# First self attention of a decoder: scores in bands of 48 keys, probabilities applied to x before the output weights

### What is the reference?

```python
def _L0_attn_ref(x, wq, wk, wv, wo, q_norm_w, k_norm_w):   # 8 heads of 128, WINDOW = 16
    xq = _rms_norm(x @ wq, q_norm_w, EPS)                  # norm over all 1024 columns
    xk = _rms_norm(x @ wk, k_norm_w, EPS)
    xv = x @ wv
    ...
    rel = pos[None, :] - pos[:, None]
    bias = slopes[:, None, None] * rel.astype(jnp.float32)
    invalid = (rel > 0) | (rel < -WINDOW)                  # a query sees itself and 16 keys before
    bias = jnp.where(invalid[None, :, :], NEG, bias)
    scores = jnp.einsum('bhqd,bhkd->bhqk', q, k) * scale + bias[None]
    probs = jax.nn.softmax(scores, axis=-1)
    y = jnp.einsum('bhqk,bhkd->bhqd', probs, v)
    y = y.transpose(0, 2, 1, 3).reshape(Bx, Tx, N_HEADS * HEAD_DIM)
    return y @ wo

x = _layernorm(x + _L0_attn_ref(x, ...))
x = _layernorm(x + _L0_xattn_ref(x, fside_BxSxS_0, ctx_1024, ctx_1024, ...))  # fside_BxSxS_0: (64, 128, 128)
x = _layernorm(x + _L0_ffn_ref(x, ...))                    # 8 experts, top 2, and a shared one
x = _layernorm(x + _L1_attn_ref(x, ...))
x = _layernorm(x + _L1_xattn_ref(x, ctx_1024, ...))        # ctx_1024: (64, 120, 128)
x = _layernorm(x + _L1_ffn_ref(x, ...))
```

### What does the change do?

The first self attention gets a function of its own, `attend_window`. For each group of 32 queries it computes the scores of only 48 keys (16 before the group and its own 32): 32 matmuls per sequence, each with 32 columns of weights, whose outputs lie in four partition groups of 32. Masks, exponentials and scaling work on 48 keys a head instead of 128, heads lie 64 columns apart, and two heads share one transpose, so 4 transposes replace 8. U = x N is gone. In its place the probabilities are applied to x (8 matmuls, 48 rows each, the two heads of a transpose in rows 0 and 64, x rows of each group loaded a second time into `near` by four further DMAs per sequence), and the result Y is copied to SBUF and multiplied by N, 8 matmuls summed over heads. The scaling of the probabilities is two tensor_tensor instructions instead of eight tensor_scalar. The output of a sequence comes one pipeline step later than before.

```diff
-    K.alibi = K.sb("alibi", [P, WH * P])
+    K.alibi = K.sb("alibi", [P, WH * 48])
...
+def attend_window(K, D, tag, x_dram, out_dram, nseq):
+    nc = K.nc
+    ring = 4
+    GROUPS, KEYS, PLACE = 4, 48, 64
+    BEFORE = KEYS - 32
+    M, N = K.Mself, K.Nself
+    last_gain = P ** -0.5
+    scores = [K.S[0][:, 0:512], K.S[0][:, 512:1024]]
+    xM_bank = [K.S[1][:, 0:512], K.S[1][:, 512:1024]]
+    turns, inputs = K.W[0], K.W[1]
+    Y_bank = [K.W[2], K.W[3]]
...
+        near = [sb(f"near{i}", [P, GROUPS, P]) for i in range(ring)]
+        sT = [sb(f"sT{i}", [P, 2 * (P + BEFORE)]) for i in range(ring)]
+        pT = [sb(f"pT{i}", [P, 4 * P]) for i in range(2)]
+        Y = [sb(f"Y{i}", [P, 2, 4 * P]) for i in range(2)]
...
+        span = (-5, 12, (nseq - 5) // ring * ring, nseq + 6)
+        CLEARED = 4 * ring
+        head = lambda t, h: t[:, h * PLACE:h * PLACE + KEYS]
+        heads = lambda t: t[:, 0:WH * PLACE].rearrange("p (h k) -> p h k", k=PLACE)[:, :, 0:KEYS]
+        group = lambda g: slice(32 * g, 32 * g + 32)
...
+                    if l.live:
+                        if not looped(l) and l.n == 0:
+                            sp.wait_ge(cleared, CLEARED)
+                        need(sp, Y_ps, (l - 4).done(2))
+                        own = x_dram[l.n].rearrange("(g k) d -> k g d", k=32)
+                        for at in (0, PLACE):
+                            sp.dma_start(near[l.slot][at + BEFORE:at + KEYS, :, :], own).then_inc(near_in[l.slot], 16)
+                            sp.dma_start(near[l.slot][at:at + BEFORE, 1:GROUPS, :],
+                                         own[32 - BEFORE:32, 0:GROUPS - 1, :]).then_inc(near_in[l.slot], 16)
...
+            def _(pe):
+                pe.wait_ge(cleared, CLEARED)
+                def step(c):
+                    t, m, g, b, a, o = c - 3, c + 1, c + 2, c, c + 3, c - 4
+                    if t.live:
+                        need(pe, squared, m.done(2) if m.live else nseq * 2)
+                        need(pe, pT_sb, (t - 1).done())
+                        for n in range(4):
+                            if n % 2 == 0:
+                                need(pe, weighed, t.done(2, 1 + n // 2))
+                            last = pe.transpose(turns[:, n * P:(n + 1) * P], pr[t.slot][:, n * P:(n + 1) * P], K.ident[:])
+                        last.then_inc(pT_ps, 1)
+                    if m.live:
+                        need(pe, sT_sb, m.done())
+                        for half in range(2):
+                            need(pe, xM_sb, (m - 1).done(2, half + 1))
+                            for j in range(4):
+                                h = 4 * half + j
+                                last = pe.matmul(xM_bank[half][:, j * P:(j + 1) * P], M[:, h * P:(h + 1) * P],
+                                                 sT[m.slot][:, 0:P], start=True, stop=True)
+                            last.then_inc(xM_ps, 1)
+                    if g.live:
+                        need(pe, xT_sb, g.done())
+                        if t.live:
+                            need(pe, pT_sb, t.done())
+                        else:
+                            need(pe, squared, (g - 1).done(2))
+                        pe.matmul(turns[:, 0:2 * P], xT[g.slot][:], K.Gram[:], start=True, stop=True).then_inc(gram_ps, 1)
+                    if b.live:
+                        need(pe, xM_sb, b.done(2))
+                        need(pe, biased, (b - 2).done())
+                        for h in range(WH):
+                            for i in range(GROUPS):
+                                last = pe.matmul(head(scores[b.slot % 2], h)[group(i), :],
+                                                 xM[b.slot % 2][:, h * P + 32 * i:h * P + 32 * i + 32],
+                                                 sT[b.slot][:, P + 32 * i:P + 32 * i + KEYS],
+                                                 start=True, stop=True)
+                                if h == WH - 1:
+                                    last.then_inc(S_ps, 1)
+                    if (a - 1).live:
+                        need(pe, xT_sb, (a - 1).done())
+                    if (g - 1).live:
+                        need(pe, sT_sb, (g - 1).done())
+                    if (o - 1).live:
+                        need(pe, summed, (o - 1).done())
+                    if o.live:
+                        need(pe, Y_sb, o.done(2))
+                        for h in range(WH):
+                            last = pe.matmul(inputs[:, 3 * P:4 * P], Y[o.slot % 2][:, h % 2, (h // 2) * P:(h // 2 + 1) * P],
+                                             N[:, h * P:(h + 1) * P], start=(h == 0), stop=(h == WH - 1))
+                        last.then_inc(out_ps, 1)
+                    if g.live:
+                        need(pe, scaled, g.done(2))
+                        pe.transpose(inputs[:, P:2 * P], xs[g.slot % 2][:, 0:P], K.ident[:])
+                        pe.transpose(inputs[:, 2 * P:3 * P], xs[g.slot % 2][:, P:2 * P], K.ident[:]).then_inc(sT_ps, 1)
+                    if a.live:
+                        need(pe, x_in[a.slot], a.landed())
+                        pe.transpose(inputs[:, 0:P], x[a.slot][:], K.ident[:]).then_inc(xT_ps, 1)
+                    if t.live:
+                        need(pe, pT_sb, t.done())
+                        need(pe, near_in[t.slot], t.p * 64 + 64)
+                        need(pe, Y_sb, (t - 1).done(2))
+                        for i in range(GROUPS):
+                            for k in range(2):
+                                rows = slice(PLACE * k, PLACE * k + KEYS)
+                                last = pe.matmul(Y_bank[k].rearrange("p (n q) -> p n q", n=4)[:, :, group(i)],
+                                                 near[t.slot][rows, i, :],
+                                                 pT[t.slot % 2][rows, :].rearrange("p (n q) -> p n q", n=4)[:, :, group(i)],
+                                                 start=True, stop=True)
+                                if i == GROUPS - 1:
+                                    last.then_inc(Y_ps, 1)
+                pipeline(pe, step, ring, nseq, *span)
+            def _(act):
+                def copy_Y(o, k):
+                    if o.live:
+                        need(act, out_ps, (o - 2).done())
+                        need(act, Y_ps, o.done(2, k + 1))
+                        act.copy(Y[o.slot % 2][:, k, :], Y_bank[k]).then_inc(Y_sb, 1)
+                def copy_xM(m, half):
+                    if m.live:
+                        need(act, xM_ps, m.done(2, half + 1))
+                        need(act, S_ps, (m - 2).done(GROUPS))
+                        act.copy(xM[m.slot % 2][:, 512 * half:512 * half + 512], xM_bank[half]).then_inc(xM_sb, 1)
+                def exps(e, some):
+                    if e.live:
+                        if some[0] == 0:
+                            need(act, inverted, (e - 4).done())
+                            need(act, maxed, e.done())
+                        for h in some:
+                            last = act.activation(head(pr[e.slot], h), head(pr[e.slot], h), ACT.Exp,
+                                                  bias=nmax[e.slot % 2][:, h:h + 1], accum_out=tot[e.slot][:, h:h + 1])
+                        if some[-1] == WH - 1:
+                            last.then_inc(exped, 1)
+                def step(c):
+                    m, e, o = c + 1, c - 1, c - 4
+                    copy_Y(o, 0)
+                    copy_Y(o, 1)
+                    exps(e, range(0, 1))
+                    copy_xM(m, 0)
+                    exps(e, range(1, 3))
+                    copy_xM(m, 1)
+                    exps(e, range(3, WH))
+                pipeline(act, step, ring, nseq, *span)
+            def _(dve):
+                for i in range(ring):
+                    dve.memset(sT[i][:, P:P + BEFORE], 0.0).then_inc(cleared, 1)
+                    dve.memset(pr[i][:, 0:WH * PLACE].rearrange("p (h k) -> p h k", k=PLACE)[:, :, KEYS:], 0.0).then_inc(cleared, 1)
+                    for at in (0, PLACE):
+                        dve.memset(near[i][at:at + BEFORE, 0, :], 0.0).then_inc(cleared, 1)
+                def step(c):
+                    t, n, g, b, r, a, o = c - 3, c - 5, c + 2, c, c - 2, c + 3, c - 4
+                    if n.live:
+                        need(dve, counted, n.done())
+                    if t.live:
+                        need(dve, Y_ps, (t - 2).done(2))
+                        need(dve, pT_ps, t.done())
+                        dve.tensor_copy(pT[t.slot % 2][:], turns[:]).then_inc(pT_sb, 1)
+                    if n.live:
+                        dve.bn_aggr(mv[n.slot % 2][:], stats[n.slot % 2][:]).then_inc(meaned, 1)
+                    if r.live:
+                        need(dve, exped, r.done())
+                        need(dve, weighed, (r - 4).done(2))
+                        dve.reciprocal(inv[r.slot][:], tot[r.slot][:]).then_inc(inverted, 1)
```

(170 more changed lines are left out.)

### What does the profiler show before the change?

The page is one execution under the profiler, slowest core; times in us unless marked ns, Lnnn a source line. Parts: engine busy times, 40 slices in busy tenths (PEclk is TensorE's granted clock), DMA queues, the critical chain, the costliest instruction groups (busy, mean ns, idle before and its releaser), DMA issues. The chain is left out here.

```text
span 3204.3 us, 88723 instructions
## 1 busy us (share of the span) xinstructions
PE 2850.8 (89%) x26256; PEld 2336.8 (73%) x26383; DVE 2216.2 (69%) x6122; ACT 1785.0 (56%) x6327; POOL 1511.7 (47%) x3745
## 2 busy tenths in 40 slices
PE   2499999979999999978888969999999899999995
PEld 2388888866666666648667758888888688888884
DVE  1277777756666666656333459999998488888887
ACT  1265556644555555531456647777777466666663
POOL 0144444442333333317675458777777244444442
PEclk7799999988999999989999989999999899999997
DMA  9200000001111111103332211111110100000000
GB/s 220 26 23 22 22 22 23 23 26 32 38 38 37 37 36 36 32 24 89 80 78 72 64 49 44 41 44 42 41 44 27 29 27 26 26 23 26 26 20 11
DMA packets 244002, 131.80 MB, mean 41 GB/s; under 512 B 47904, under 2 KB 237728, under 8 KB 243872
## 3 DMA queue, kind: packets, MB, share of 16 engines
q1 hardware_dynamic: 235168, 112.22, 13.9%
q0 software_dynamic: 8704, 17.97, 1.7%
HBM read 73.34 MB, written 48.51 MB: 38 GB/s over the span
## 5 line engine op out<-in xcount | busy, mean ns | idle before, releaser
L1096 ACT ACTIVATE pr<-psS,small 128x128 f32<-128x128 f32 x1024 | 364.9, 386 | 183.9 <-DVE small L1186 166.7
L1503 ACT ACTIVATE pr<-psT 120x512 f32<-120x512 f32 (+1 forms) x512 | 278.0, 595 | 279.2 <-PE psT L1409 279.2
L835 POOL TENSOR_SCALAR pr<-pr,small 128x128 f32<-128x128 f32 (+1 forms) x1024 | 359.6, 373 | 34.5 <-DVE small L778 28.3
L1249 POOL TENSOR_SCALAR self_Qx<-self_qk,headmask 128x128 f32<-128x128 f32 x1024 | 370.3, 387 | 0.0
L1548 DVE TENSOR_REDUCE small<-psS 128x4 f32<-128x992 f32 x256 | 303.3, 1185 | 92.5 <-PE psS L1413 92.3
L1399 PE MATMUL psT<-cross_Qm,cross_xf 32*120 32x512 f32 (+1 forms) x1024 | 307.2, 643 | 33.8 <-DVE cross_xoT L1596 30.4
L847 POOL TENSOR_TENSOR small<-small,eps 128x1 f32<-128x1 f32 x128 | 24.5, 191 | 659.5 <-issue 382.5
L615 ACT ACTIVATE pr<-psS,small 128x120 f32<-128x120 f32 x512 | 185.9, 392 | 172.2 <-DVE small L797 172.2
L1058 PEld LDWEIGHTS psS<-self_qk,self_Qx 128*128 128x128 f32 x2048 | 254.8, 192 | 18.6 <-issue 0.3
L1058 PE MATMUL psS<-self_qk,self_Qx 128*128 128x128 f32 x2048 | 257.0, 276 | 0.0
L1096 ACT ACTIVATION_READ_ACCUMULATOR pr<-psS,small 128x1 f32 x1024 | 228.9, 224 | 0.0
(11 more groups left out here) (337 smaller groups left out, 8344.3 us busy)
## 6 DMA issues: line engine op xcount, KB each, us to landing
self_parts<-results SPq DMA_DIRECT2D x64, 192.0 KB, 2.3
experts_xb<-slots SPq DMA_DIRECT2D x144, 65.0 KB, 1.9
slots<-zeros SPq DMA_DIRECT2D x72, 128.0 KB, 5.8
between<-self_xo SPq DMA_DIRECT2D x128, 64.0 KB, 1.6
cross_x<-between SPq DMA_DIRECT2D x128, 64.0 KB, 1.8
cross_res<-between SPq DMA_DIRECT2D x128, 64.0 KB, 1.7
cross_cx<-in_ctx SPq DMA_DIRECT2D x128, 60.0 KB, 1.8
self_x<-in_x SPq DMA_DIRECT2D x64, 64.0 KB, 1.7
```

The source lines that it names most:

```text
L835: last = pool.tensor_scalar(pr[w.slot][:, h * P:h * P + keys], pr[w.slot][:, h * P:h * P + keys], inv[w.slot][:, h:h + 1], 1.0, ALU.mult, ...
L1096: last = act.activation(pr[e.slot % 4][:, cols], K.S[e.slot % 2][:, cols], ACT.Exp, bias=nmax[e.slot % 4][:, n:n + 1], accum_out=tot[k.slo ...
L1249: last = pool.tensor_scalar(Qx[b.slot % 2][:, h, :], qk[b.slot][:, 0:P], K.headmask[:, h:h + 1], 1.0, ALU.mult, ALU.mult)
L1503: act.activation(PT[k][0:sizes[ck], half], T[0:sizes[ck], half], ACT.Exp).then_inc(exped, 1)
```

### What were the times without the change?

| | us |
|---|---|
| time before, median of 3 runs | 3201.68 (3196.98 to 3204.82) |
| the profiled execution's own time / its span | 3206.08 / 3204.3 |

### Did it help?

The kernel now needs 3.6% less time.

The kernel with the change takes 3087.29 us (median of 4 runs, 3083.66 to 3093.17), beside 3203.25 us for the kernel before on the same chip (3196.98 to 3207.07): ratio 0.9639, 95% interval 0.962 to 0.9659, 116 us less. The profiled execution has a span of 3081.9 us.

A forecast was written before the change was run, and what follows sets the result against it. TensorE was taken to bound the first self attention: 8.81 - 0.4 - 1.7 + 0.95 - 0.3 = 7.4 us a step, 1.4 us less, 87 us over 62 steps. Predicted: 3115 us, 3075 to 3170 in 8 of 10 cases.

The forecast's parts named there:

- The bound: First self attention: TensorE, busy for all of 100 us, sets the step of 8.81 us; its saved time all counts.
- The scores: TensorE's score block: 64 instructions put at 1.7 us a step, at most 2.1, instead of 2.0.
- the forecast 87 us: Whole kernel: 1.4 us less a step over 62 steps, all of it on the path.
- Y: New TensorE block: eight matmuls of 128 columns in two overlapping row tiles, estimated to add 0.95 us a step.
- transposes: TensorE before xM: four of eight transposes leave, about half of their slot, 0.4 us a step.
- U: TensorE: four instructions of 512 columns at about 0.43 us each leave, 1.7 us a step.
- No other engine takes over as the bound: VectorE, ScalarE and GpSimd get lighter work and had 26 us or more of 100 free, so none becomes the bound.
- The chain from gram over squares, power and scaling to the transposes: Within a step: stays about as long and should fit beneath scores and output.
- The four further DMAs a sequence: Loads of x rows for Y: issued three steps ahead; no cost entered in the sum.
- The other side: Column and row tiles do not overlap: scores 3.5 us, Y 1.9, step 10.1, kernel 3285 us; slower given 0.07.

### Why the direction and range were right and two terms of the sum were not

**The bound.** The prediction said that TensorE sets the step of the first self attention, 8.81 us, and that every microsecond taken from it counts. It does. After the change TensorE is busy for 99.94 of 100 us, a step is 7.02 us, and 64 sequences x 1.79 us = 115 us is what the stage lost (597.6 to 483.0 us) and nearly all of the 116 us of the kernel. With the 32 score matmuls issued twice a full step was 0.68 us longer and the kernel took 53 us more. This is the main cause of the outcome: less work on TensorE, per step 1.72 us of U and 1.07 us of scores and 0.44 us of transposes less, 1.09 us of Y and 0.36 us in the two blocks with gaps more.

**The scores, mis-sized.** The prediction put them at 1.7 us a step, 0.3 less than the 2.0 that it read for before (1.89 from weight load to weight load; the 2.0 ran from a weight load to a matmul). They take 0.82, 1.07 less, and this term makes up for more than the whole distance between the forecast 87 us and the measured 116. It was priced from another stage, where 32 instructions with 32 columns of weights and 128 moving columns took 1.08 us. The prediction let only a little of that go for 48 columns, about 27 ns an instruction being left (1.7 us / 64), because it held weight loads to be the part that stays. It does not stay: 64 instructions take 0.82 us, 12.8 ns each. What stands behind that is shown by the order of the matmuls. With all 8 heads of one group of queries in a row, so that 16 instructions follow each other in one column tile, the same work took 2.41 us, 38 ns an instruction, and the kernel 100 us more. So an instruction of 48 columns takes 38 ns in its own tile, and when the four tiles take turns they get through 2.9 times as many in the same time, weight loads included. The Trainium skill (TensorEngine Tiling (Array Packing), Key Properties) says that different tiles can load weights and multiply in parallel, and the traces agree: 64 weight loads of 110 ns each fit into 0.75 us when the tiles take turns, and need 2.35 us one tile after the other. The Trainium skill (TensorE: Matmul & The Clock Gate, The mechanism) also says that a weight load overlaps a running matmul only when the row group differs; a few lines above that, it names the background weight buffer as a second way. All four tiles here use all 128 rows, and the loads (302.16 to 302.91 us) run under the matmuls (302.16 to 303.05) all the same, as they do in the full-width blocks, where loads of 192 ns follow each other every 0.11 us. So the row group does not decide here; which way is taken, no run shows.

**The gaps, left out.** The prediction had no term for them. Each step, TensorE's weight loads now stand still for 0.33 us ahead of the scores and 0.17 us ahead of Y, and the profile names no engine for which they wait. In the kernel before, with full-width blocks on both sides, the scores followed the gram block at once (0.33 us for the whole gram block, 0.63 with the gap). The same 0.33 us appeared when the new scores were put into the kernel before. The two blocks that hold the gaps grew by 0.30 and 0.06 us, 0.36 us a step or an estimated 23 us of the kernel. The Trainium skill (TensorEngine Tiling (Array Packing), Key Properties) says: "Changing tiling mode (not just tile) drains the TensorE". The two gaps stand exactly where full-width blocks give way to column tiles and to row tiles, which fits this; no run took them away. Their sizes follow the matmul ahead of them: the first load of the scores comes 0.31 us after the start of the last gram matmul of 256 columns (301.85 to 302.16), that of Y 0.20 us after the start of the last transpose of 128 columns (305.09 to 305.29). The way back waits alike: the transposes' first load comes 0.20 us after the start of Y's last matmul (306.18 to 306.38), where in a full-width block the next load starts together with the matmul. That share is counted in the 1.09 us of Y.

**Y, transposes and U.** Y was expected at 0.95 us by the overlap of two row tiles and takes 1.09; with its two tiles one after the other instead of in turns it took 1.64, and the kernel 35 us more. The transposes gave 0.44 for 0.4, and U 1.72 for 1.7.

**"No other engine takes over as the bound".** True of the changed kernel, but the reason given, that VectorE, ScalarE and GpSimd had 26 us or more of 100 free, is too weak. The new scores alone, put into the kernel before, took 0.75 us a step from TensorE (1.08 of scores, less the gap of 0.33) and only 11 us from the kernel, not the 46 that this would give: TensorE's weight loads then waited 0.6 us a step for VectorE, whose copies stood behind mask, maxima and a scaling of x that waited for GpSimd. And the changed kernel with 1.94 us more of scaling on GpSimd, all of it ahead of the power that the scaled x waits for, took 61 us more, half of what the change had won, with GpSimd busy for only 157 of 300 us. Ahead of that power GpSimd has about 1.94 - 1.10 = 0.84 us of slack in a step, not the 4.7 us that its 66% of idle time suggest. VectorE's mask and maxima at twice their new price left the step at 7.03 us, so with GpSimd light VectorE has that much room. The change did cash TensorE's time, and the chain through the other engines grew shorter along with it: mask and maxima went from 2.4 to 1.1 us, the scaling from 2.8 to 1.0, of which 1.42 and then 0.97 stood ahead of the power, and the new function also puts the mask ahead of the scaling of x. Which of these was needed for that is not shown: the run with more scaling put 2.9 us ahead of the power, twice what stood there before, and no run had the old scaling in its old order, or the old prices of both engines together. The chain from gram over squares, power and scaling to the transposes did fit beneath scores and output, as the prediction said, but by less than a microsecond. The four further DMAs a sequence cost nothing that shows: between 200 and 500 us no engine has a wait for them.

**The other side.** The case with no overlap, 3285 us, did not come. What keeps it away is the order in which the code issues the matmuls: with all heads of one tile in a row the scores take 2.41 us instead of 0.82, and the kernel 100 us more; even that is less than the 3.5 us that this case put on them.

### What carries over to other kernels?

When small matmuls go to different tiles of TensorE, put consecutive ones into different tiles: here the order of two loops was worth 100 us for the scores and 35 us for Y. Price such a block by the time of one instruction in its own tile, divided by rather less than the number of tiles (2.9 for four column tiles, 1.5 for two row tiles here), and add a gap where the shape of the tile changes. When a bound engine gets lighter, follow the chain through the others (what stands ahead of the short operation that the bound engine waits for), since their busy share does not tell how soon they bind. And when such a chain is tested, put back the old order along with the old price.

### What did the runs show of the hardware?

- Four column tiles in turns: a float32 pair of weight load and matmul with 32 columns of weights and 48 moving columns took 12.8 ns, against 38 ns within one tile, 2.9 times as fast. With 128 such pairs instead of 64 it was 12.3 ns. With 32 moving columns in every fourth pair (the new scores in the kernel before) 64 pairs took 0.81 us, the same; whether this is a floor was not tried.
- Two row tiles of 48 rows in turns: 1.09 us for 16 instructions of 128 columns, against 1.64 us one tile after the other.
- Weight loads stand still for 0.33 us between a full-width matmul of 256 columns and column tiles, and for 0.17 us between a full-width transpose of 128 columns and row tiles.
